# Attention in the deep layers' pairs only, and five moves of transfers and buffers

## The edit

The attention's points are those of the pairs alone (pairs 15 and 16 of each half still hold none), from the first point on; a unit's pieces stand over 9 points instead of 13. The five moves: GpSimd waits for the x blocks to land between its weight loads, and converts h2 from two tiles later on; the second piece of the first weight is narrowed ahead of the first variance; the W stage's G12 lies in the third scratch block (t3) instead of the spill buffer; x is loaded into w3's output buffers and added there in the eviction, so that the partial sum has two terms instead of three; the partial sums use three pairs of buffers instead of two triples, with loads two tiles ahead.

```diff
+    g12_up = s_tm[:, 1024:1536].bitcast(BF16)[:, 0:512]
...
-    trio = [[s_ps[0][:, :], s_ps[1][:, :], s_hatt[:, 18 * OWN:19 * OWN].bitcast(F32)],
-            [s_hatt[:, c * OWN:(c + 1) * OWN].bitcast(F32) for c in (19, 20, 21)]]
+    duo = [[s_ps[0][:, :], s_ps[1][:, :]]] + [[s_hatt[:, c * OWN:(c + 1) * OWN].bitcast(F32) for c in (k, k + 1)] for k in (18, 20)]
...
-    quiet = {first_point[s] + n for s, (kind, _, i) in enumerate(STEPS) if kind == "H" and i in (15, 16) for n in range(5)}
-    points = [p for p in range(n_points) if p not in quiet]
+    points = [first_point[s] + n for s, (kind, _, i) in enumerate(STEPS) if kind == "H" and i not in (15, 16) for n in range(5)]
...
-    base = [3 + u * (n_used - 3) // NU for u in range(NU)]
+    base = [u * n_used // NU for u in range(NU)]
...
-        put(att_v, base[u] + 4, "weigh", u)
-        put(att_v, min(base[u] + 5, n_used - 1), "total", u)
-        put(att_t, base[u] + 6, "PT", u)
-        put(att_a, base[u] + 6, "ptcopy", u)
-        put(att_t, base[u] + 9, "values", u)
-        put(att_v, base[u] + 10, "close", u)
-        put(att_t, base[u] + 12, "gT", u)
-        put(att_a, base[u] + 12, "gcopy", u)
-        put(att_s, base[u] + 13, "store", u)
+        put(att_v, base[u] + 3, "weigh", u)
+        put(att_v, min(base[u] + 4, n_used - 1), "total", u)
+        put(att_t, base[u] + 4, "PT", u)
+        put(att_a, base[u] + 4, "ptcopy", u)
+        put(att_t, base[u] + 6, "values", u)
+        put(att_v, base[u] + 7, "close", u)
+        put(att_t, base[u] + 8, "gT", u)
+        put(att_a, base[u] + 8, "gcopy", u)
+        put(att_s, base[u] + 9, "store", u)
...
         cast(0)
         narrow(0)
+        narrow(1)
         v.wait_ge(q_cst, 16)
...
             if r and oc == 0:
-                v.wait_ge(q_spA, spA[31])
+                v.wait_ge(a_h, a_out(31, "C22"))
...
-        def partial_sum(m):
-            tile = m // 2
-            a, b, c = trio[tile & 1]
-            if m % 2 == 0:
-                v.wait_ge((q_pa, q_pb)[tile & 1], 48 * (tile // 2 + 1))
-                v.tensor_add(a, a, b).then_inc(v_ps, 1)
-            else:
-                v.wait_ge(v_ps, m)
-                v.tensor_add(a, a, c).then_inc(v_ps, 1)
+        def partial_sum(tile):
+            a, b = duo[tile % 3]
+            v.wait_ge(q_pl[tile % 3], 32 * (tile // 3 + 1))
+            v.tensor_add(a, a, b).then_inc(v_ps, 1)
...
-                v.tensor_scalar(s_oo[i][:, :], p_f[G & 1][:, :], cst(C_S3 + oc), None, ALU.mult).then_inc(v_p, 1)
+                v.scalar_tensor_tensor(s_oo[i][:, :], p_f[G & 1][:, :], cst(C_S3 + oc), s_oo[i][:, :],
+                                       ALU.mult, ALU.add).then_inc(v_p, 1)
...
         load_x(2)
+        g.wait_ge(*x_at(2))
         load_wm(4)
+        load_x(3)
+        g.wait_ge(*x_at(3))
         load_wm(5)
-        load_x(3)
         load_wm(6)
+        load_x(4)
+        g.wait_ge(*x_at(4))
         load_wm(7)
-        for b in range(4, NB):
+        for b in range(5, NB):
...
-        for k in range(N_HALO + 1, 4 * NB):
+        for k in range(N_HALO + 3, 4 * NB):
...
+        def load_x_tile(k):
+            hf, oc = k // 8, k % 8
+            if k >= 4:
+                s.wait_ge(q_o1[k & 3], 32 * (k // 4))
+            s.dma_start(s_oo[k & 3][:, :].rearrange("p (b t) -> p b t", b=2),
+                        x_in.ap().rearrange("b p c t -> p c b t")[:, oc, HB + 2 * hf:HB + 2 * hf + 2, :]).then_inc(q_o1[k & 3], 16)
...
+        def fetch_terms(tile):
+            hf, oc = tile // 8, tile % 8
+            for term, buf in zip((d_o1, d_r1), duo[tile % 3]):
+                s.dma_start(buf, term.ap()[oc][:, hf * 1024:(hf + 1) * 1024]).then_inc(q_pl[tile % 3], 16)
+
+        for tile in range(3):
+            fetch_terms(tile)
         for tile in range(16):
...
+            s.wait_ge(v_ps, tile + 1)
             if tile:
-                store_sum(tile - 1)
-        store_sum(15)
+                s.wait_ge(q_ps, 16 * tile)
+            s.dma_start(d_o1.ap()[tile % 8][:, tile // 8 * 1024:(tile // 8 + 1) * 1024], duo[tile % 3][0]).then_inc(q_ps, 16)
+            if 1 <= tile < 14:
+                fetch_terms(tile + 2)
```

More of the change, by code:

```diff
@@ L330, in build_nc @@
     q_rl, q_os = [sem(f"q_rl{i}") for i in range(7)], [sem(f"q_os{i}") for i in range(7)]
-    q_pa, q_pb, q_ps, v_ps = sem("q_pa"), sem("q_pb"), sem("q_ps"), sem("v_ps")
+    q_pl, q_ps, v_ps = [sem(f"q_pl{i}") for i in range(3)], sem("q_ps"), sem("v_ps")
     t_stat, t_gm, t_f, t_h, t_p = sem("t_stat"), sem("t_gm"), sem("t_f"), sem("t_h"), sem("t_p")
@@ L428, in build_nc @@
         put(att_a, base[u] + 2, "exps", u)
-        put(att_v, base[u] + 4, "weigh", u)
-        put(att_v, min(base[u] + 5, n_used - 1), "total", u)
-        put(att_t, base[u] + 6, "PT", u)
-        put(att_a, base[u] + 6, "ptcopy", u)
-        put(att_t, base[u] + 9, "values", u)
-        put(att_v, base[u] + 10, "close", u)
-        put(att_t, base[u] + 12, "gT", u)
-        put(att_a, base[u] + 12, "gcopy", u)
-        put(att_s, base[u] + 13, "store", u)
+        put(att_v, base[u] + 3, "weigh", u)
[7 more added lines that the diff above has]
+        put(att_s, base[u] + 9, "store", u)
         if u + 1 < NU:
-            put(att_s, base[u] + 3, "kvload", u + 1)
+            put(att_s, base[u] + 2, "kvload", u + 1)
         if u + 2 < NU:
-            put(att_s, base[u] + 6, "load", u + 2)
+            put(att_s, base[u] + 5, "load", u + 2)
         if u % 16 == 15 and u + 1 < NU:
-            put(att_s, base[u] + 4, "table", u // 16 + 1)
+            put(att_s, base[u] + 3, "table", u // 16 + 1)
     def after(table):
@@ L1045, in vector_prog @@
         scaled(0)
-        narrow(1)
         narrow(2)
@@ L1196, in gated @@
             if r and oc == 0:
-                v.wait_ge(q_spA, spA[31])
+                v.wait_ge(a_h, a_out(31, "C22"))
             F = in_place(0, oc // 2)
             for b in range(2):
-                dst = F["B2" + "12"[b]] if oc & 1 else (tA["G12"] if b else F["B11"])
+                dst = F["B2" + "12"[b]] if oc & 1 else (g12_up if b else F["B11"])
                 v.scalar_tensor_tensor(dst, p_f[1][:, b * 512:(b + 1) * 512], cst(C_S2 + oc),
@@ L1206, in forms_up @@
             F = in_place(0, j)
-            forms(n_up(r, j), F["B11"], tA["G12"], F["B21"], F["B22"], F)
+            forms(n_up(r, j), F["B11"], g12_up, F["B21"], F["B22"], F)
         def forms_h(g):
@@ L1272, in pair @@
                 v.wait_ge(a_h, a_out(g - 1, "C22"))
+            else:
+                v.wait_ge(v_t, n_up(r, 16))
             v.tensor_add(t3, X, t2).then_inc(v_e, 1)
@@ L1377, in out @@
                 v.tensor_mul(hatt[:, c, t0:t0 + 512], sg[("C11", "C22", "C12", "C21").index(what)], src).then_inc(v_g, 1)
-            if 2 <= n <= 17:
-                partial_sum(2 * (n - 2) + 1)
             if n == 18:
@@ L1390, in unit @@
                 for i in range(4):
-                    v.wait_ge(q_o1[i], 16 * 4)
+                    v.wait_ge(q_o1[i], 32 * 4)
             out("C11", s_pc[0][1][:, :])
@@ L1396, in unit @@
             if 1 <= n <= 16:
-                partial_sum(2 * (n - 1))
+                partial_sum(n - 1)
             if n == 0:
@@ L1516, in vector_prog @@
                 v.wait_ge(t_p, G + 1)
-                if n_w3 >= 4:
-                    v.wait_ge(q_o1[i], 16 * (n_w3 // 4))
-                v.tensor_scalar(s_oo[i][:, :], p_f[G & 1][:, :], cst(C_S3 + oc), None, ALU.mult).then_inc(v_p, 1)
+                v.wait_ge(q_o1[i], 32 * (n_w3 // 4) + 16)
+                v.scalar_tensor_tensor(s_oo[i][:, :], p_f[G & 1][:, :], cst(C_S3 + oc), s_oo[i][:, :],
+                                       ALU.mult, ALU.add).then_inc(v_p, 1)
                 n_w3 += 1
@@ L1863, in gpsimd_prog @@
                 up(0, k - (4 * NB - 6))
-        n_w3c = n_early - 24
+        n_w3c, n_wo = n_early - 24, 0
         for r in range(2):
@@ L1873, in gpsimd_prog @@
                     n_w3c += 1
-                elif 33 <= n < 41:
-                    convert_wo(n - 33)
+                elif n >= 33 and n_wo < 8:
+                    convert_wo(n_wo)
+                    n_wo += 1
         g.wait_ge(q_cw, 16 * 40)
@@ L2110, in last_matrix @@
                     store_o1(k - 1)
+                if k >= 2 and k + 2 < 16:
+                    load_x_tile(k + 2)
                 if hf == 1 and oc & 1:
@@ L2138, in sync_prog @@
         s.wait_ge(t_av, NU)
+        for k in range(4):
+            load_x_tile(k)
         last_matrix(0)
@@ L2144, in sync_prog @@
         for i in range(4):
-            s.wait_ge(q_o1[i], 16 * 4)
+            s.wait_ge(q_o1[i], 32 * 4)
         s.wait_ge(v_xn2, 32)
         s.wait_ge(t_o, 32)
-        def store_sum(tile):
-            s.wait_ge(v_ps, 2 * tile + 2)
-            s.dma_start(d_o1.ap()[tile % 8][:, tile // 8 * 1024:(tile // 8 + 1) * 1024], trio[tile & 1][0]).then_inc(q_ps, 16)
-        for tile in range(16):
[L2154 to L2163, removed]
```

(10 more changed lines are left out.)

## The computation

```python
xn = layernorm(x)
# sparse-offset attention with a gate, then a gated feed-forward of 2816
q, k, v = split(rmsnorm(xn) @ w_qkv)          # 16 heads of 64
scores  = q . k[t - offset] * scale + pos_bias # offsets 0..32, 48..128, and seven of 192..1536
a  = xn + (softmax(scores) . v[t - offset] * sigmoid(rms @ w_gate + b_gate)) @ w_out
a  = a + silu(rmsnorm(a) @ w_ffn_gate) * (rmsnorm(a) @ w_ffn_up) @ w_ffn_down
# a ternary feed-forward of 4096 with two hidden layers
h  = silu(xn @ w1 * s1) * (xn @ w2 * s2)
h  = gelu(h @ h1 * s)
h  = gelu(h @ h2 * s)
return x + a + h @ w3 * s3
```

## Baseline

| | |
|---|---|
| time, median of 3 | 3249.06 us (3247.07 to 3396.27) |
| the profiled execution | 3250.01 us, span of its slowest core 3248.4 us |
| spans of the 8 cores | 3216.9 to 3248.4 us |
| PE busy | 3127.9 us, 96% |
| DVE busy | 2073.2 us, 64% |
| ACT busy | 1024.7 us, 32% |
| granted TensorE clock, mean | 0.986 |

### One profiled run, no edit

How to read it: one execution, slowest core, us unless ns; L and a number is a source line. 1 busy time by engine, 2 the same in 40 slices (tenths; PEclk the granted TensorE clock), 3 DMA queues, 4 the chain that set the end, 5 groups by cost and what they waited for, 6 DMA issues and landing times.

```text
span 3248.4 us, 47153 instructions; the slowest of 8 cores (3216.9 to 3248.4 us)
## 1 busy us (share of the span) xinstructions
PE 3127.9 (96%) x15800; PEld 1434.3 (44%) x15800; DVE 2073.2 (64%) x2690; ACT 1024.7 (32%) x1855; POOL 226.3 (7%) x429
## 2 busy tenths in 40 slices
PE   5989999999999999999999999999999999999999
PEld 2434444444444444444444444444444444444444
DVE  4334188867775777767887777667777113477773
ACT  2544333432332233233443323222333000244420
POOL 0001000010100011100001000000000000000000
PEclk8999999999999999999999999999999999999999
DMA  8966766678877577876667776767666765677454
GB/s 229 229 134 154 161 128 130 116 144 151 170 152 203 170 144 148 156 164 130 119 123 145 160 155 136 174 198 151 139 146 129 271 226 162 150 186 194 113 142 138
DMA packets 253001, 517.13 MB, mean 159 GB/s; under 512 B 37968, under 2 KB 156128, under 8 KB 243808
## 3 DMA queue, kind: packets, MB, share of 16 engines
q0 software_dynamic: 61200, 235.43, 40.7%
q1 hardware_dynamic: 188912, 268.21, 28.0%
q10 hardware_dynamic: 2656, 10.49, 1.0%
HBM read 606.03 MB, written 121.40 MB: 224 GB/s over the span
## 4 chain that ended last, share of the span: by engine, by line
PE 77%; DMA 9%; DVE 7%; issue 4%; ACT 2%; SPq 0%; DVEq 0%; ACTq 0%; POOLq 0%
PE p_f L754 40%; PE p_f L730 11%; PE p_gm L622 7%; PE p_f L964 6%; DMA s_hatt<-x_in 2%; PE p_f L849 2%; PE p_o L808 2%; PE p_f L908 1%; DMA d_o<-s_hatt 1%; PE p_sr L849 1%; DVE s_acc L1129 1%; DMA d_g<-s_gs 1%; PE p_o L908 1%; PE p_o L849 1%; DMA s_slab<-wm_in 1%
## 5 line engine op out<-in xcount | busy, mean ns | idle before, releaser
L754 PE MATMUL p_f<-s_F,s_slab 128*128 128x512 bf16 x4784 | 1057.3, 380 | 6.1 <-DVE s_slab L1230 5.6
L754 PEld LDWEIGHTS p_f<-s_F,s_slab 128*128 128x128 bf16 x4784 | 460.4, 98 | 551.8 <-issue 11.4
L754 PE MATMUL p_f<-s_F,s_blk 128*128 128x512 bf16 x2384 | 540.6, 383 | 6.7 <-DVE s_F L1191 3.4
L622 PE MATMUL p_gm<-s_wm,s_xa 128*128 128x512 bf16 x1408 | 314.9, 386 | 40.3 <-ACT s_kv L1569 28.3
L754 PEld LDWEIGHTS p_f<-s_F,s_blk 128*128 128x128 bf16 x2384 | 230.2, 98 | 277.2 <-issue 18.7
L730 PE MATMUL p_f<-s_blk,s_slab 128*128 128x512 bf16 x944 | 224.6, 383 | 10.9 <-DVE s_stA L1201 7.5
L622 PEld LDWEIGHTS p_gm<-s_wm,s_xa 128*128 128x128 bf16 x1408 | 138.8, 99 | 215.6 <-issue 56.1
L964 PE MATMUL p_f<-s_R,s_slab 128*128 128x512 bf16 x1024 | 222.9, 380 | 2.3 <-DMA s_R<-d_hid 2.3
L1669 ACT ACTIVATE s_stA<-s_tm,s_cst 128x512 bf16<-128x512 f32 x188 | 134.4, 720 | 275.0 <-DVE s_tm L1280 186.1
L1129 DVE TENSOR_REDUCE s_acc<-s_prod 128x256 f32<-128x1792 f32 x64 | 207.2, 3238 | 0.0
L1263 DVE TENSOR_TENSOR s_tm<-p_f,s_tm 128x512 f32<-128x512 f32 x64 | 44.2, 691 | 205.3 <-PE p_f L754 195.7
(11 more groups left out here) (225 smaller groups left out, 3691.9 us busy)
## 6 DMA issues: line engine op xcount, KB each, us to landing
s_slab<-h_in POOLq DMA_DIRECT2D x156, 512.0 KB, 6.5
s_ksp<-d_kv SPq DMA_DIRECT2D x192, 256.0 KB, 6.2
s_blk<-h_in POOLq DMA_DIRECT2D x76, 512.0 KB, 7.5
s_slab<-w_in POOLq DMA_DIRECT2D x54, 512.0 KB, 6.0
s_F<-d_frm SPq DMA_DIRECT2D x10, 1920.0 KB, 18.5
d_hid<-s_stA SPq DMA_DIRECT2D x32, 512.0 KB, 3.5
s_slab<-d_w POOLq DMA_DIRECT2D x16, 1024.0 KB, 9.6
d_frm<-s_stA SPq DMA_DIRECT2D x30, 384.0 KB, 4.1
```

Source lines behind the costliest of these rows:

```text
L622: mm = t.matmul(p_gm[gi & 3][:, :], xa3[p][:, kc, tt * 128:(tt + 1) * 128], wm3[m][:, kc, :], start=(kc == 0), stop=(kc == 7))
L754: mm = t.matmul(bank, wt[:, j * 128:(j + 1) * 128], s_F[i // 16][form][:, j * 512:(j + 1) * 512], start=(start and j == 0), stop=(j == 15) ...
```

## A guess before measuring

The prediction took TensorE, busy 96% of the span, as the bound, so only its waits counted: 3249 - 38 + 45, near 3256 us, range 3205 to 3325 us.

## Measured

New time over old: 1.0209, so slower.

The changed kernel takes 3319.43 us (median), against 3254.29 us for the kernel before in the same comparison: ratio 1.0209, 95% interval [1.0194, 1.0224], so slower by about 2.1%, some 65 us. Executions in which one die was disturbed are left out of all ratios; where too few were left for an interval, the undisturbed times are given instead.

The account below looks back on a forecast made before the run.

Parts of the forecast that it names:

- Both terms of the sum: Over the whole kernel: about 38 us less from shorter TensorE waits, and about 45 us more from the attention's denser placement.
- Start of the kernel, partial sums, scratch: TensorE waits at start, late and at the second W stage shrink 15, 13, 6 us; earlier first weight 4 us.
- waits for partial sums: Late in the kernel, partial sums hold the unit loop 16.7 us; 13 us of this was to go.
- wait for stores: At the start, evictions wait 28.3 us for stores competing with weight and conversion transfers; 15 us was to go.
- The cost of the placement: In the pairs, closer steps of a unit add 0.7 us of TensorE wait per unit or pair, about 45 us.
- one phase of five: Where softmax to transpose spans only two products, some 7 us, for 3.3 us softmax and 2.5 us queued exponentials.
- VectorE as the bound: In the pairs, VectorE becomes the bound at 2 us a pair, giving about 3330 us; no separate chance given.

## Review

### Why the prediction held in its range and missed in its size

The main cause of the slowdown is the attention's new place: the chains of a unit over VectorE, ScalarE and TensorE are in part longer than the products that now stand between their points, so TensorE waits. With the five moves alone and the attention as before the kernel took 0.9927 of the time before; the whole change took 1.0209. The placement so costs about 92 us. The traces show what these are. Core 5 with the whole change spans 3310.5 us, core 3 with the moves alone 3214.0 us, 96 us less. TensorE's waits for VectorE and ScalarE in the attention's pieces rose by 64 us (12.3 to 76.2 us). A wait for the x halves, the part of x that the second W stage reads, brought 11 us. The same 15,800 matmuls took 25 us longer at a lower granted clock (TensorE busy 3121.3 and 3145.8 us, mean clock 0.990 and 0.981), and a wait of 6 us for a load of queries went away.

That it matters where the chains stand among the products is shown by two kernels with exactly one unit in each pair: started at the pair's first point it took 3304 us, and started at its third point, with the softmax behind VectorE's sums of weight blocks and the transposes two products on, 3470 us. The transposes of the weights waited 0 us in the one and 140 us in the other. In the changed kernel too it was the 12 units that begin at a pair's third point that had TensorE wait before these transposes, 27.0 of 29.2 us.

- The forecast was 3256 us, within 2%, in a range of 3205 to 3325 us. The measured 3319 us lies in the range, near its end, but it is 2.1% slower, and over 2% had been given 0.18. The range held by its width: its upper end lay near the 3330 us of a rival that did not come. Both terms of the sum missed to the same side.
- Start of the kernel, partial sums, scratch: forecast 38 us of gain. With these moves alone the gain was 0.73%, about 24 us. The waits for partial sums fell as forecast (16.7 to 3.2 us), the wait for stores by 10 us instead of 15. What the sum left out is that w3 now also loads x. On the four cores that end last this stage took 298 us instead of 286 us; VectorE's addition waited up to 31.8 us for one load of x to land, and TensorE for VectorE. With the moves alone it was 295 and 298 us on two cores, so these 12 us are a cost of the moves.
- The cost of the placement was the term mis-sized: 0.7 us of wait a unit, 45 us, for one chain, from the softmax to the transposes of the weights, in one phase of five. It cost 92 us by the ratios. The place was right, all 12 units of that phase waited, and for this chain alone the 45 us were even too much: TensorE waited 29.2 us there. Its parts were not all right: the exponentials, put at 2.5 us, take 3.5 us with the table load (1319.24 to 1322.7 us in one stall of the trace after), and copies behind them wait for a second load of 1.28 us. What failed is that no other chain stood in the sum. Against the moves alone the wait before the queries' transposes grew from 8.9 to 18.0 us, before the scores from 3.4 to 15.0 us, and before the transposes of the gated values from nothing to 14.0 us. The 25 us of lower clock weren't in it either.
- SyncE's queue wasn't in the sum. The load of the x halves stood behind a unit's load that waited 5.9 us for VectorE, and on the slowest core TensorE waited 10.8 us for the halves at the second W stage.
- VectorE as the bound, the prediction's rival for 3330 us, didn't come: it is busy 86% in the pairs, not 91%. In the kernel with one unit a pair from its first point VectorE itself idled 3.6 us a pair. And where that kernel had a block's last sum ahead of the unit's long sum, its last 14 pairs ran at 25.6 us each with a full unit, VectorE busy the same 86% and TensorE without a wait. Yet the amount of VectorE's work isn't without weight, as it stands in the chains. Leaving 2.7 us out of a sum in each unit brought the kernel to 3266 us, about half of the placement's cost: the wait before the scores fell from 15.0 to 4.6 us and the one for the x halves went, while those before the three transposes stayed at 52 us together (59 us in the change).
- What stays open: how much of the change's loss each single chain carries, since a stall in one gives slack to the next. A kernel with only the transposes of the weights later has no time, as it comes to a standstill. Also open is whether any placement in the pairs alone reaches the 3222 us of the moves. The nearest one tried, with 60 units in pairs and four in the W stages, took 3298 us: it exchanged chain waits for late loads of keys and values.

### What to carry to other kernels

When work is laid between the products of the bounding engine, cost it by its chains: from the first operation that may start late, through every queue ahead of it, to the instruction that needs it, in products. The busy share of the helping engine says little; the same load cost 2.6 us a pair more in one phase than in another. Sum over all chains, not only the one that looks worst. Look at every queue, also at the one that only issues transfers, for a wait that now stands ahead of something urgent.

### What the runs showed of the hardware

A stall costs more than its length. After two waits of TensorE in the kernel after, of 2.54 and 1.69 us, with a group of transposes between them, 32 matmuls took 8.21 us, where 32 took 7.07 us later in the same run. The granted clock in this stretch, in the third column from the right (before it each engine's busy time, behind it the DMA share and GB/s):

```profile
1320.00:1330.00 10.00, 5.77 (x30) 2.62 (x28) 8.86 (x8) 6.94 (x17) 0.00 (x0) 0.83 0.18 61
1330.00:1360.00 30.00, 29.60 (x160) 13.74 (x159) 21.91 (x28) 9.83 (x20) 3.16 (x6) 1.00 0.69 143
```

A granted 0.83 is a mean over time at 1.2 and at 2.4 GHz, after some four microseconds of little work. In the run started at the third point the mean over the whole span was 0.972, against 0.985 from the first point.

Each unit makes ScalarE load its table twice, at 1.283 us each, since exponentials and GELU alternate. The Trainium skill, "ScalarE: Activation LUTs", section "What ACT_TABLE_LOAD costs", gives the load about 1283 ns and a drain of about 1380 ns besides. The trace agrees with the first; of the second it shows nothing, for the load at 1322.75 us followed directly on the last exponential (1322.15, 0.49 us, and its accumulator read), and the first exponential of the unit started 0.02 us after its load.
